# An eight-head latent attention and feed-forward kernel: nine dummy matmuls at the start in place of twelve, and another order of the first products on TensorE and ScalarE

## The edit

Three dummies fewer are issued at the start. The product of the last key chunk, `keys(3)`, moves ahead of `piece(3)`. The weight product of the seven other heads moves from behind `piece(5)` to behind `piece(4)`; the two small products of the query biases move from behind `piece(7)` to ahead of it, and they write to bank 0 in place of bank 1, so that their wait for a copy of the keys falls away. ScalarE's copies are put in the same order.

```diff
-    WARM_START, WARM_NORM = 12, 11
+    WARM_START, WARM_NORM = 9, 11
...
-        u_out = bank(1)[:, 0:TILES]
+        u_out = bank(0)[:, 0:TILES]
...
             keys_hi(1)
             keys_f(0)
             keys_hi(2)
+            keys_hi(3)
             keys_f(1)
-            keys_hi(3)
             act.wait_ge(wq_ps, 2)
             for r in range(2):
                 nc.scalar.copy(wq[:, 1:HEADS, r, 0:R], wq_out[:, :, 0:R]).then_inc(wq_ok, 1)
             nc.scalar.copy(uw[:, 1:HEADS], wq_out[:, :, R]).then_inc(wq_ok, 1)
             keys_f(2)
+            keys_f(3)
             queries(1)
-            keys_f(3)
...
             piece(1)
             keys(2)
             piece(2)
+            keys(3)
             piece(3)
-            keys(3)
             piece(4)
-            piece(5)
 
             pe.wait_ge(in_qwr, 16)
             pe.wait_ge(kf_ok, 1)
...
                 last = nc.tensor.matmul(wq_out[:, h, :], uqr_sb[:, h, :], ukr_sb[:, h, :],
                                         start=True, stop=True)
             last.then_inc(wq_ps, 1)
+            piece(5)
             piece(6)
+
+            pe.wait_ge(wq_ok, WQ_ALL)
+            query_biases()
             piece(7)
-
-            pe.wait_ge(wq_ok, WQ_ALL)
-            pe.wait_ge(kf_ok, 2)
-            query_biases()
```

## The computation

```python
c_q  = h_t @ W_DQ + b_DQ                    # 2048 x 32
c_kv = h_t @ W_DKV + b_DKV
q_c, k_c, v_c = (c_q @ W_UQ + b_UQ, c_kv @ W_UK + b_UK, c_kv @ W_UV + b_UV)   # 8 heads of 128
q_r = c_q @ W_QR + b_QR                     # 8 heads of 32
k_r = h_t @ W_KR + b_KR                     # 32, shared by the heads
scores = einsum(concat(q_c, q_r), concat(k_c, k_r)) / sqrt(160)
o = einsum(softmax(scores), v_c)
x = layernorm(x + o @ W_O + b_O)
x = layernorm(x + silu_ffn(x))              # hidden size 384
```

## Where the time went without the edit

| what | value |
|---|---|
| time, median of 3 runs (lowest, highest) | 105.68 us (105.66, 105.70) |
| the profiled execution | 105.79 us, span 104.0 us on the slowest core (102.5 to 104.0) |
| busy: PE, PEld, DVE, ACT, POOL | 93%, 68%, 66%, 53%, 71% |
| the chain that ended last, by engine | PE 84%, issue 6%, DVE 5%, ACT 1%, POOL 1% |
| the chain by line, largest | maxima products L725 16%, values L771 15%, scores L761 15%, L762 14%, dummies L653 5% |
| first input DMAs, issue to landing | `latw_sb` 3.9 us, first chunk of `xT_sb` (ACT queue) 4.1 us, `qwr_sb` 7.0 us |

### Its profile

How to read it: one execution, slowest core, us unless ns; L and a number is a source line. 1 busy time by engine, 2 the same in 40 slices (tenths; PEclk the granted TensorE clock), 3 DMA queues, 4 the chain that set the end, 5 groups by cost and what they waited for, 6 DMA issues and landing times.

```text
span 104.0 us, 2323 instructions; the slowest of 8 cores (102.5 to 104.0 us)
## 1 busy us (share of the span) xinstructions
PE 96.8 (93%) x864; PEld 70.8 (68%) x864; DVE 68.2 (66%) x159; ACT 55.1 (53%) x83; POOL 74.0 (71%) x88
## 2 busy tenths in 40 slices
PE   5999999999999999999999999999999999996920
PEld 2324366847996798699599779859967958462910
DVE  4202986878899599699869959959960021774552
ACT  2325875344587297567358629634736837712400
POOL 3125747948799989979998998998999999302020
PEclk9999999999999999999999999999999999999997
DMA  2989700110000000010000000001000000000001
GB/s 41 233 252 292 292 32 0 37 34 0 0 0 6 0 0 9 0 1 3 3 1 7 0 0 0 0 6 1 0 6 1 0 0 0 0 6 0 0 3 50
DMA packets 5983, 3.43 MB, mean 33 GB/s; under 512 B 4273, under 2 KB 5139, under 8 KB 5972
## 3 DMA queue, kind: packets, MB, share of 16 engines
q1 hardware_dynamic: 5640, 2.92, 11.9%
q10 hardware_dynamic: 332, 0.36, 1.2%
HBM read 2.90 MB, written 0.13 MB: 29 GB/s over the span
## 4 chain that ended last, share of the span: by engine, by line
PE 84%; issue 6%; DVE 5%; ACT 1%; POOLq 1%; POOL 1%; DVEq 0%
PE mscore L725 16%; PE ctx_ps L771 15%; PE score L761 15%; PE score L762 14%; PE mscore L653 5%; PE misc L843 3%; PE score L661 3%; DVE mx_part L481 3%; PE ctx_ps L810 2%; PE misc L668 2%; PE ctx_ps L683 2%; PE score L675 1%; ACT p_f L441 1%; PE ctx_ps L816 1%; POOLq L79 1%
## 5 line engine op out<-in xcount | busy, mean ns | idle before, releaser
L481 DVE TENSOR_REDUCE mx_part<-mscore 128x1 f32<-128x512 f32 x64 | 43.2, 689 | 9.8 <-PE mscore L725 8.4
L344 POOL TENSOR_TENSOR p_half<-p_f 128x512 f32<-128x512 f32 x30 | 38.8, 1294 | 3.1 <-ACT p_f L441 3.0
L441 ACT ACTIVATE p_f<-score 128x1024 f32<-128x1024 f32 x32 | 32.6, 1026 | 15.4 <-PE score L762 15.4
L761 PE MATMUL score<-q_hl,k_hi 128*128 128x256 f32 x128 | 33.3, 284 | 0.3 <-ACT p_f L441 0.3
L762 PE MATMUL score<-q_hm,k_lo 65*128 65x256 f32 x128 | 33.2, 284 | 0.0
L725 PE MATMUL mscore<-k_hi,q_hh 128*128 128x512 f32 x64 | 27.5, 434 | 0.3
L762 PEld LDWEIGHTS score<-q_hm,k_lo 65*128 65x128 f32 x128 | 24.3, 190 | 2.1
L761 PEld LDWEIGHTS score<-q_hl,k_hi 128*128 128x128 f32 x128 | 24.4, 191 | 1.2 <-issue 1.2
L353 POOL TENSOR_TENSOR p_fold<-p_half 128x256 f32<-128x256 f32 x30 | 22.3, 743 | 2.4
L771 PE MATMUL ctx_ps<-p_f,vals 128*32 128x256 f32 x224 | 16.5, 382 | 0.0
L725 PEld LDWEIGHTS mscore<-k_hi,q_hh 128*128 128x128 f32 x64 | 12.1, 189 | 5.6 <-issue 5.2
(11 more groups left out here) (115 smaller groups left out, 95.5 us busy)
## 6 DMA issues: line engine op xcount, KB each, us to landing
xT_sb<-in_xT SPq DMA_DIRECT2D x3, 256.0 KB, 6.4
vw_sb<-in_vw SPq DMA_DIRECT2D x1, 708.0 KB, 9.3
wint<-in_ffw SPq DMA_DIRECT2D x1, 576.0 KB, 10.2
xT_sb<-in_xT ACTq DMA_DIRECT2D x1, 256.0 KB, 4.1
qwr_sb<-in_qwr SPq DMA_DIRECT2D x1, 231.0 KB, 7.0
q_hm<-shift SPq DMA_DIRECT2D x14, 0.5 KB, 2.1
den<-ctx_sb SPq DMA_DIRECT2D x14, 0.5 KB, 2.0
latw_sb<-in_latw SPq DMA_DIRECT2D x1, 130.5 KB, 3.9
```

Of the source, the lines that this page charges most:

```text
L344: nc.gpsimd.tensor_tensor(p_half[g % 4][:, :], p_f[g % NP][:, 0:2 * T], p_f[g % NP][:, 2 * T:4 * T], ALU.add).then_inc(half_ok, 1)
L441: nc.scalar.activation(p_f[g % NP][:, :], score[g % 2][:, :], ACT.Exp, scale=SCALE).then_inc(pf_ok, 1)
L481: nc.vector.reduce_max(mx_part[:, hd * TT + t, c:c + 1], bank(4 + n % 2), AX.X).then_inc(piece_max, 1)
L761: nc.tensor.matmul(o, k_hi2[:, kt], q_hl[:, head_cols(hd)], start=True, stop=False)
```

## Forecast, written ahead of the run

TensorE was taken to set the pace from the dummies to the end. The earlier start (0.85 us) and moved biases (0.15 us) sum to a 1.0 us gain, giving 104.7 us, range 104.1 to 105.7 us.

## Measured

Change in run time: +4.1%.

The changed kernel takes 110.14 us (109.36 to 110.89), against 105.67 us before: 1.041 times the time, 95% interval 1.032 to 1.051. Ratios and counts of cores leave out slow executions, those over 1.5% above the fastest of their kernel or with one die over 1% longer than the other at a lower clock: one of four here, two of four in two of the experiments, three of 28 in the other three. The time is that of the slowest core, and the loss sits on single cores.

The account below looks back on a forecast made before the run.

Parts of the forecast that it names:

- The first step, the earlier start: At the kernel's start: nine dummies instead of twelve let real work begin 1.3 us sooner, net gain 0.7 to 1.0, taken as 0.85 us.
- the late rise of the clock: Early TensorE work: if the clock still rises at about 6.9 us, added work at half speed takes back 0.3 to 0.6 us.
- the second, that the order of products matters less: TensorE's products before the scores: moving keys 3 (0.86 us) only shifts a VectorE gap; moving the biases gains 0.15 us.
- a gap of VectorE: Around head 0's maxima products: VectorE's gap of about 0.4 us only moves forward when keys 3 move.
- The rival named for the other side: Keys and queries up to 10 us: clock rises several microseconds later, they run at half speed, about 106.7 us; slower had chance 0.15.
- The 0.15 us that the moved products were to gain: Ahead of product 7: the biases (0.54 us) go into TensorE's wait, partly free, for a gain of 0.15 us.

## Afterwards

### Why the prediction was wrong

**The main cause of the outcome.** The change moved the last key product, keys 3, ahead of product 3 of head 0's eight maxima products (0 to 7). On some cores TensorE's clock then fell again from 2.4 to 1.2 GHz. On the slowest core of the profiled execution it fell at about 14.7 us and stayed down for 13.7 us, and that core ended at 109.1 us where an undisturbed one ended at 103.2 us. The time is that of the slowest core, so one core in eight is enough. With that one move (and its copy on ScalarE) and nine dummies the kernel took 1.041 times the time before, as the whole change did; with the whole change but keys 3 put back it took 0.993.

**The first step, the earlier start, gave about the gain forecast.** It said: three dummies fewer let the work start 1.3 us sooner, of which the late rise of the clock takes back 0.3 to 0.6 us, net 0.85 us. With nine dummies and nothing else changed the kernel took 0.992 of the time before, a gain of 0.8 us (0.3 to 1.3 us). The time agrees, but its make-up was read from one core. The forecast took the dummies to end at 6.36 us and the rise to come at 6.9 us; that was the slowest core of before, while on the other seven the passes of the latent queries already took 378 to 384 ns, the upper level, and the dummies ended between 5.19 and 6.36 us. Nor was the start clear of the data: on two of eight cores with nine dummies TensorE waited 0.3 and 0.4 us for the weights. The latest first scores came at 18.08 us in place of 18.77 us, 0.7 us earlier. The rise differed by core: in the changed kernel the passes of the latent queries took 379 ns on one core and 617 to 634 ns on another, whose first scores came 0.87 us later (17.94 against 17.07 us). The Trainium skill, "TensorE: Matmul & The Clock Gate", section "What's actually happening", says that the window of the monitor behind the clock runs freely and isn't reset when a kernel starts, so that the moment of the rise varies; these rows agree that it varies.

**The step that failed is the second, that the order of products matters less.** It priced the moved products by their own durations and by VectorE's gaps, and took the clock, once risen, as given. Keys 3 were treated as 0.86 us that only shift a gap of VectorE. As to that gap it was about right: it went from product 4 to product 3 and kept its 0.4 us. But keys 3 are also the last long product that runs without a break before the scores. Between their end and the output weights stand only the maxima products, the small weight product, the biases and one query product. That stretch was 3.13 us before (13.01 to 16.14 us) and 3.67 us after (10.84 to 14.51 us on an undisturbed core). With keys 3 moved alone it was 3.91 us on an undisturbed core, 0.60 us of it idle. In the longer forms some cores fell: 6 of 24 core executions with the whole change (granted clock under 0.98, lowest 0.927), 3 of 16 with the new order and twelve dummies, 4 of 16 with keys 3 moved alone. In the 3.13 us form none did, in 72 core executions with nine dummies only and 64 with keys 3 put back. So the prediction put the clock's fall at nothing, where it cost about 6 us on the slowest core (109.1 us against 103.2 us on an undisturbed one).

That it matters how much TensorE streams in the stretch, and not only where a product stands, is supported by three dummies of 512 columns put into it: order and data stayed, the stretch grew to 3.88 us, 0 of 64 core executions fell, and the time came back to 0.998 of before. Why some cores fall and others don't is open. The fallen cores of the two profiled executions, one with the whole change and three with keys 3 moved alone, all ended their dummies early (4.50 to 4.83 us), so their clock had risen early; but another core of the changed kernel, whose dummies ended at 4.55 us, kept its clock.

**The rival named for the other side had the right resource, TensorE's clock, but another mechanism.** It was that, with less warming up and then work with gaps, the rise to 2.4 GHz comes late and the keys run at half speed, for 106.7 us. Fewer dummies alone made no such loss. On the core that fell the dummies took only 3.77 us, so the clock had risen early. It fell again afterwards, over the scores and values instead of the keys, and for longer. So 106.7 us was too little as well.

The busy share gave no warning: from 5.0 to 14.5 us TensorE is recorded busy for 9.29 us on the core that fell and for 9.35 us on one that didn't. The Trainium skill, the page named above, ties the lower level to an idle stretch in the table of that same section. In these rows of the changed kernel the engine was recorded busy when the clock fell, and the measurement decides. The recorded ends of matmuls are modelled, however, so short pauses between products need not show. Which core falls in an execution changes from one to the next.

**The 0.15 us that the moved products were to gain came out at 0.11 us, up to the first scores.** From the start of the second key product to the first scores the cores of before took 9.86 to 9.88 us (8.90 to 18.77 us on the slowest), the undisturbed cores of the changed kernel 9.74 to 9.77 us (7.31 to 17.07 us on one). That holds although VectorE got a second gap (0.28 us, ahead of the eighth maxima product), since the biases now stand in front of that product. With keys 3 put back it was 9.78 to 9.81 us. A gain of this size can't be told from the times: with keys 3 put back the kernel took 0.993 of before (0.989 to 0.996), with nine dummies alone 0.992 (0.988 to 0.997).

**A second, smaller loss on cores that kept their clock.** One core of the changed kernel began its scores at 17.08 us and ended at 103.3 us; another began at 17.30 us and still ended earlier, at 102.5 us. The rows differ in a VectorE copy of 64x256 elements that met a GpSimd addition. The core that ended at 103.3 us, from the timelines of the two engines:

```profile
55.30 1.41 DVE L505 CAST q_hm<-q_hh 64x256 fp32r<-64x256 f32 x1
```

```profile
55.29 1.28 POOL L344 TENSOR_TENSOR p_half<-p_f 128x512 f32<-128x512 f32 x1
```

The core that ended at 102.5 us:

```profile
55.49 0.28 DVE L505 CAST q_hm<-q_hh 64x256 fp32r<-64x256 f32 x1
```

```profile
55.48 1.44 POOL L344 TENSOR_TENSOR p_half<-p_f 128x512 f32<-128x512 f32 x1
```

On the first core the copy waited for the addition, and TensorE then waited 0.7 us for the query parts behind the copy. On the second the addition took 0.16 us longer, and TensorE had no such wait. The long copy stood on seven of eight profiled cores of the changed kernel, on six of eight with the three dummies in the stretch, on three of eight with keys 3 moved alone, on one of eight before, on one of eight with nine dummies alone, and on none with keys 3 put back. The three dummies themselves cost 0.22 us ahead of the first scores (9.97 to 10.00 us from the second key product, in place of 9.74 to 9.77 us). That the copy costs a further part of the gain in that run is read from these traces; it was not tried by itself.

### What to carry to other kernels

Price a move of a long TensorE product by what it leaves behind, too: look at the stretch of short products after it, and keep a long one in its midst, or put a few dummies there (here they cost 0.22 us and no core fell). Look at the granted clock of every core in several executions, since one core of eight that falls sets the time and the busy share doesn't show it. Change the warm-up and the order in separate steps: here fewer dummies gained 0.8%, and the new order hid it.

### What the runs showed of the hardware that was not expected

TensorE's clock can fall again in mid-kernel with the engine recorded busy for 98% of the 9.5 us ahead (9.29 us), and the fall then lasted 13.7 us, through dense score products, before the upper level was granted again. With nine dummies and only keys 3 moved two falls lasted 13.7 us as well, and a third 6.8 us (14.5 to 21.3 us), on a core that ended at 105.0 us.

A VectorE copy of 64x256 elements from SBUF to SBUF took 0.28 us on one core, beside a GpSimd addition of 1.44 us, and 1.41 us on another, beside one of 1.28 us. The recorded starts are 10 ns apart on both cores, the addition first, so the rows don't show in advance which engine will wait. The Trainium skill, "SBUF — State Buffer", section "Who interferes with whom", says that VectorE, in some of its modes, and GpSimd share a port pair, that whoever issues first holds it for the whole instruction, and that the other blocks fully. The two pairs of rows agree that one engine waits: in each, one engine has its short time and the other the longer one. Which of the two was first they don't show.
